# Centring on ScalarE, and the attention's output projection in three f16 passes

## The diff under test

The output projection took the transposed attention (f32) times `wo_sb` (f32, with the gate's eight columns beside the 256). It now takes f16 halves, scaled by 16 and by 256, in the three passes of `PASSES`. ACT's copy out of PSUM writes the high half, and a new DVE instruction in the same bank writes the low half. `split_weights`, run once by DVE in step 0, makes the halves of the weights. The two DVE instructions that read the product become `scalar_tensor_tensor`, since they also undo the scales. Centring moves from DVE to ACT, for which POOL makes one more product before its power and one after it.

```diff
+SCALE_A, SCALE_O = 16.0, 256.0
...
+        wo_parts = carve("a", P, DT * WO_COLS).bitcast(F16).rearrange("p (s t n) -> p s t n", s=2, t=DT)
-        attT = carve("b", P, DT, T)
+        attT_parts = carve("b", P, DT * T).bitcast(F16).rearrange("p (s j t) -> p s j t", s=2, j=DT)
...
             def routed_factor(st):
...
                 pool.tensor_tensor(var2, mv2[:, 1:2], eps_two, ALU.add).then_inc(ln2_var, 1)
-                pool.wait_ge(ln2_var, b + 1)
+                pool.tensor_tensor(minus_mean2, mv2[:, 0:1], minus_one, ALU.mult).then_inc(ln2_var, 1)
+                pool.wait_ge(ln2_var, 2 * (b + 1))
                 pool.tensor_tensor(ln2, var2, minus_half, ALU.pow).then_inc(ln2_rstd, 1)
+                pool.wait_ge(ln2_rstd, b + 1)
+                pool.tensor_tensor(shift2, minus_mean2, ln2, ALU.mult).then_inc(ln2_shift, 1)
...
-                nc.scalar.activation(attT, tail_bank[:, 0:DT * T].rearrange("p (j t) -> p j t", j=DT),
-                                     ACT.Copy).then_inc(attT_copied, 1)
+                nc.scalar.activation(attT_parts[:, 0], tail_bank[:, 0:DT * T].rearrange("p (j t) -> p j t", j=DT),
+                                     ACT.Copy, scale=SCALE_A).then_inc(attT_copied, 1)
+
+            def centre(st):                                   # ACT, ahead of copy_factor
+                b, par = st.batch(3), st.parity(3)
+                act.wait_ge(ln2_shift, b + 1)
+                nc.scalar.activation(row_tile[par][:, 0:D], row_tile[par][:, D:], ACT.Identity, bias=shift2, scale=ln2
+                                     ).then_inc(centred_ready, 1)
...
                     if st.exists(2):                          # scores, quad 2
-                        pe.wait_ge(attT_copied, st.batch(2) + 1)
+                        pe.wait_ge(attT_low_ready, st.batch(2) + 1)
...
             def project_attention(st):
-                pe.wait_ge(attT_copied, st.batch(2) + 1)
+                pe.wait_ge(attT_low_ready, st.batch(2) + 1)
+                if not st.in_loop and st.batch(2) == 0:
+                    pe.wait_ge(wo_split, 2)
                 for j in range(DT):
-                    mm = pe.matmul(tail_bank[0:T, 0:WO_COLS], attT[:, j, :], wo_sb[:, j, :],
-                                   start=j == 0, stop=j == DT - 1)
+                    for n, (w_part, a_part) in enumerate(PASSES):
+                        mm = pe.matmul(tail_bank[0:T, 0:WO_COLS], attT_parts[:, a_part, j, :], wo_parts[:, w_part, j, :],
+                                       start=j == 0 and n == 0, stop=j == DT - 1 and n == len(PASSES) - 1)
...
-            def centre(st):                                   # DVE, ahead of keys_low(.., 1)
-                dve.wait_ge(ln2_rstd, b + 1)
-                nc.vector.tensor_scalar(row_tile[par][:, 0:D], row_tile[par][:, D:], mv2[:, 0:1], ln2, ALU.subtract,
-                                        ALU.mult).then_inc(centred_ready, 1)
...
+            def attention_low(st):                            # DVE, behind keys_low(.., 1)
+                b = st.batch(2)
+                dve.wait_ge(attT_copied, b + 1)
+                nc.vector.scalar_tensor_tensor(
+                    out=attT_parts[:, 1], in0=tail_bank[:, 0:DT * T].rearrange("p (j t) -> p j t", j=DT), scalar=SCALE_A,
+                    in1=attT_parts[:, 0], op0=ALU.mult, op1=ALU.subtract).then_inc(attT_low_ready, 1)
...
             def add_residual(st):
-                nc.vector.tensor_tensor(row_tile[par][:, D:], tail_bank[0:T, 0:D], x_res[par], ALU.add).then_inc(x1_ready, 1)
+                nc.vector.scalar_tensor_tensor(out=row_tile[par][:, D:], in0=tail_bank[0:T, 0:D],
+                                               scalar=1.0 / (SCALE_A * SCALE_O), in1=x_res[par], op0=ALU.mult, op1=ALU.add
+                                               ).then_inc(x1_ready, 1)
...
-                nc.vector.tensor_tensor(logits, tail_bank[0:T, D:WO_COLS], logits, ALU.add).then_inc(gate_added, 1)
+                nc.vector.scalar_tensor_tensor(out=logits, in0=tail_bank[0:T, D:WO_COLS], scalar=1.0 / (SCALE_A * SCALE_O),
+                                               in1=logits, op0=ALU.mult, op1=ALU.add).then_inc(gate_added, 1)
                 nc.vector.bn_stats(st2, row_tile[par][:, D:]).then_inc(ln2_stats, 1)
                 wait_apart(dve, ln2_stats, b + 1, dve_passed)
+                wait_apart(dve, ln2_shift, b, dve_passed)
                 nc.vector.bn_aggr(mv2, st2).then_inc(ln2_mean, 1)
...
+                    dve.wait_ge(wo_gate_copied, 1)            # DVE, step 0 only
+                    split_weights(wo_loaded, 16, wo_parts, wo_sb, SCALE_O, wo_split)
```

More of the change, by code:

```diff
@@ L205, in build @@
         wv_parts = carve("a", P, DT * D).bitcast(F16).rearrange("p (s t d) -> p s t d", s=2, t=DT)
-        wo_sb = carve("a", P, DT, WO_COLS)
+        wo_sb = arena_w[:, (DIRECT - 2) * W_CHUNK:(DIRECT - 2) * W_CHUNK + DT * WO_COLS].rearrange("p (t n) -> p t n", t=DT)
+        wo_parts = carve("a", P, DT * WO_COLS).bitcast(F16).rearrange("p (s t n) -> p s t n", s=2, t=DT)
         gw_sb = carve("a", P, DT, EXPERTS)
@@ L231, in build @@
         shift1 = carve("a", T, 1)
+        minus_mean2 = carve("a", T, 1)
+        shift2 = carve("a", T, 1)
         row_tile = [carve("a", T, 2 * D) for _ in range(2)]
@@ L365, in build @@
         bk_scaled = sem("bk_scaled")
-        gate_bias_added = sem("gate_bias_added")
         wq_scaled = sem("wq_scaled")
-        bq_scaled = sem("bq_scaled")
         wv_split = sem("wv_split")
@@ L385, in build @@
         x_tail_loaded = sem("x_tail_loaded")
-        mask_cleared = sem("mask_cleared")
         mask_loaded = sem("mask_loaded")
@@ L425, in build @@
         attT_copied = sem("attT_copied")
+        attT_low_ready = sem("attT_low_ready")
+        wo_split = sem("wo_split")
         wo_ready = sem("wo_ready")
@@ L433, in build @@
         centred_ready = sem("centred_ready")
+        ln2_shift = sem("ln2_shift")
         ln2_copied = sem("ln2_copied")
@@ L486, in build @@
         N_CONST_POOL = 2
-        N_MEMSETS = 15
+        N_MEMSETS = 16
         R_KEEP, R_MASK_BIAS, R_MASK_KEYS = 2, 3, 3 + QUADS
@@ L512, in _ @@
             sp.dma_start(b1_rows, b1.rearrange("e (f p) -> (e f) p", p=P)).then_inc(b1_loaded, 16)
-            sp.wait_ge(mask_cleared, 1)
+            sp.wait_ge(const_dve, 1)
             for g in range(QUADS):
@@ L1005, in step @@
                 if st.exists(3):
+                    centre(st)
                     copy_factor(st)
@@ L1033, in _ @@
             normalize_queries(1, 1)
-            act.wait_ge(bq_scaled, 1)
+            act.wait_ge(wq_scaled, 2)
             queries_high(0)
@@ L1499, in _ @@
         def _(dve):
-            dve.memset(mask_rows, 0.0).then_inc(mask_cleared, 1)
+            dve.memset(mask_rows, 0.0).then_inc(const_dve, 1)
             for i in range(2):
@@ L1542, in scale_queries @@
                 nc.vector.tensor_scalar(wq_sb, wq_in, SCALE_Q * DH ** -0.5, None, ALU.mult).then_inc(wq_scaled, 1)
-                nc.vector.tensor_scalar(bq_sb, bq_sb, SCALE_Q * DH ** -0.5, None, ALU.mult).then_inc(bq_scaled, 1)
+                nc.vector.tensor_scalar(bq_sb, bq_sb, SCALE_Q * DH ** -0.5, None, ALU.mult).then_inc(wq_scaled, 1)
             def spread_biases():
@@ L1618, in first_gate_bias @@
                 nc.vector.tensor_tensor(gate_logits[:, 0, :], gate_logits[:, 0, :], gate_bias, ALU.add
-                                        ).then_inc(gate_bias_added, 1)
+                                        ).then_inc(bvo_ready, 1)
             def queries_stats(b, parity, half):
@@ L1656, in spread_maxima @@
                                         ).then_inc(max_rows_ready, 1)
-            def centre(st):
-                b, par = st.batch(3), st.parity(3)
-                dve.wait_ge(ln2_rstd, b + 1)
-                nc.vector.tensor_scalar(row_tile[par][:, 0:D], row_tile[par][:, D:], mv2[:, 0:1], ln2, ALU.subtract,
-                                        ALU.mult).then_inc(centred_ready, 1)
             def divide_heads(st):
@@ L1682, in add_residual @@
                 if not st.in_loop and b == 0:
-                    dve.wait_ge(gate_bias_added, 1)
-                nc.vector.tensor_tensor(logits, tail_bank[0:T, D:WO_COLS], logits, ALU.add).then_inc(gate_added, 1)
+                    dve.wait_ge(bvo_ready, 2)
+                nc.vector.scalar_tensor_tensor(out=logits, in0=tail_bank[0:T, D:WO_COLS], scalar=1.0 / (SCALE_A * SCALE_O),
+                                               in1=logits, op0=ALU.mult, op1=ALU.add).then_inc(gate_added, 1)
                 dve.wait_ge(x1_ready, b + 1)
@@ L1708, in step @@
                     first_gate_bias()
-                if st.exists(3) and (st.in_loop or st.base != B + 2):
-                    centre(st)
+                    dve.wait_ge(wo_gate_copied, 1)
+                    split_weights(wo_loaded, 16, wo_parts, wo_sb, SCALE_O, wo_split)
                 if st.exists(-1):
```

(5 more changed lines are left out.)

## What the kernel has to compute

```python
x = x + mha(q=layernorm(x), k=ctx, v=ctx, mask)      # ... ends in  out @ wo_w + wo_b
xl = layernorm(x)
xn = xl * rsqrt(mean(xl * xl) + 1e-6) * rms_w
top1 = argmax(softmax(xn @ gate_w.T)); score = max(softmax(...))
x = x + score * (silu(xn @ W1[top1] + b1[top1]) @ W2[top1] + b2[top1])
```

## Where the time went without the edit

| | |
|---|---|
| median of 3 runs | 859.08 us (858.43 to 859.79) |
| the profiled execution | 860.71 us, span 858.9 us |
| TensorE busy | 773.1 us (90%) |
| DVE busy | 567.1 us (66%) |
| POOL busy | 523.8 us (61%) |
| ACT busy | 435.9 us (51%) |
| mean granted TensorE clock | 0.961 of full speed |

### Profiler output for the unedited kernel

How to read it: one execution, slowest core, us unless ns; L and a number is a source line. 1 busy time by engine, 2 the same in 40 slices (tenths; PEclk the granted TensorE clock), 3 DMA queues, 4 the chain that set the end, 5 groups by cost and what they waited for, 6 DMA issues and landing times.

```text
span 858.9 us, 27918 instructions
## 1 busy us (share of the span) xinstructions
PE 773.1 (90%) x8480; PEld 549.3 (64%) x8480; DVE 567.1 (66%) x1823; ACT 435.9 (51%) x1032; POOL 523.8 (61%) x753
## 2 busy tenths in 40 slices
PE   4799999999999999999999999982499899989894
PEld 3466666666666666666666666651378778777673
DVE  4767777777777777777777777746456555554442
ACT  3366666666666666666666666551033233322231
POOL 5776777677777777767767767653524454455411
PEclk8799999999999999999999999995599999999997
DMA  5776677767875788678767885723511222122110
GB/s 166 199 195 185 161 201 198 199 156 196 202 200 151 199 209 226 168 210 209 220 175 206 208 226 155 194 73 146 172 54 50 77 81 75 59 85 79 48 32 7
DMA packets 103240, 129.94 MB, mean 151 GB/s; under 512 B 12974, under 2 KB 89800, under 8 KB 102665
## 3 DMA queue, kind: packets, MB, share of 16 engines
q1 hardware_dynamic: 96744, 115.98, 50.5%
q0 software_dynamic: 5600, 12.87, 4.9%
q10 hardware_dynamic: 832, 0.27, 0.1%
HBM read 93.94 MB, written 36.06 MB: 151 GB/s over the span
## 4 chain that ended last, share of the span: by engine, by line
PE 89%; issue 5%; DVE 3%; DMA 1%; ACT 1%; POOL 0%; ACTq 0%; POOLq 0%; DVEq 0%
PE ps L1454 12%; PE ps L1474 12%; PE ps L1244 10%; PE ps L1209 10%; PE ps L1203 9%; PE ps L1260 8%; PE ps L1274 8%; PE ps L1183 5%; PE ps L1295 4%; PE ps L1323 4%; PE ps L1309 2%; PE ps L1298 1%; PE ps L1439 1%; PE ps L1194 1%; PE ps L1316 1%
## 5 line engine op out<-in xcount | busy, mean ns | idle before, releaser
L912 ACT ACTIVATE arena_b<-ps 128x448 f32<-128x448 f32 (+1 forms) x384 | 193.9, 540 | 120.4 <-PE ps L1203 87.6
L1643 DVE CUSTOM_DVE_ANT_0 arena_w<-ps,arena_w 112x375 bf16<-112x375 f32 x256 | 140.3, 548 | 78.1 <-PE ps L1183 73.2
L1070 ACT ACTIVATE arena_b<-ps,b_sb 128x256 f32<-128x256 f32 (+1 forms) x168 | 62.6, 438 | 153.8 <-PE ps L1454 93.5
L1643 DVE CUSTOM_DVE_ANT_0 arena_b<-ps,arena_w 112x375 bf16<-112x375 f32 x256 | 139.9, 546 | 0.0
L1209 PE MATMUL ps<-arena_b,arena_w 128*128 128x448 bf16 x384 | 131.6, 357 | 0.4 <-DVE arena_b L1654 0.4
L1203 PE MATMUL ps<-arena_b 128*128 128x224 f16 x768 | 131.9, 260 | 0.0
L1474 PE MATMUL ps<-arena_w,arena_b 128*128 x840 | 102.5, 274 | 17.6 <-issue 17.2
L1454 PE MATMUL ps<-arena_b,w_parts 128*128 128x256 f16 (+1 forms) x1008 | 108.2, 258 | 3.2 <-issue 2.9
L1474 PEld LDWEIGHTS ps<-arena_w,arena_b 128*128 128x128 f16 x840 | 80.1, 98 | 37.4 <-issue 27.2
L1454 PEld LDWEIGHTS ps<-arena_b,w_parts 128*128 x1008 | 88.8, 98 | 18.1 <-issue 5.0
L1203 PEld LDWEIGHTS ps<-arena_b 128*128 128x128 f16 x768 | 72.6, 98 | 42.5 <-issue 6.5
(11 more groups left out here) (204 smaller groups left out, 1273.7 us busy)
## 6 DMA issues: line engine op xcount, KB each, us to landing
arena_b<-k_spill SPq DMA_DIRECT2D x128, 192.0 KB, 4.0
arena_b<-in_L_ffn_W SPq DMA_DIRECT2D x64, 256.0 KB, 4.8
arena_b<-q_spill SPq DMA_DIRECT2D x128, 112.0 KB, 4.4
k_spill<-arena_b SPq DMA_DIRECT2D x32, 384.0 KB, 2.6
arena_b<-in_ctx SPq DMA_DIRECT2D x32, 375.0 KB, 5.1
arena_w<-in_x SPq DMA_DIRECT2D x64, 112.0 KB, 4.8
q_spill<-arena_w SPq DMA_DIRECT2D x32, 224.0 KB, 2.1
rows<-arena_w SPq DMA_DIRECT2D x32, 224.0 KB, 2.3
```

The costliest lines, as they stand in the source:

```text
L912: nc.scalar.activation(probsT[u % PROB_BUFFERS][0:n], scoreT_bank[c][0:n, 0:QUAD * T], ACT.Exp, scale=1.0 / SCALE_SCORES).then_inc(probs_r ...
L1070: last = nc.scalar.activation(h_act[g % H_BANKS][:, i * n:(i + 1) * n], ps[:, 1 + g % H_BANKS, i * n:(i + 1) * n], ACT.Silu, bias=b1_sb[:, ...
L1643: nc.vector.tensor_tensor_reduce(out=masked_scores[r % 2], in0=shared_bank[r][0:T, 0:S], in1=mask_bias, scale=-1.0, scalar=3.4e38, op0=ALU ...
```

## Expected

TensorE was taken to bound the attention's loop, waiting for DVE in every quarter of a step. Readers' 2.5 us and 1 us for split and drained steps gave 859.1 + 2.5 + 1 = 862.6, taken as 862 us, range 855 to 867.

## On the chip

About level: a run takes 0.35% more time than it did.

| | before | after |
|---|---|---|
| median | 859.4 us (20 runs, 854.9 to 862.2) | 862.53 us (20 runs, 860.3 to 866.2) |
| ratio, after to before | | 1.0035, 95% interval 1.0023 to 1.0048 |
| profiled execution, its span | 860.71 us, 858.9 us | 862.69 us, 861.0 us |
| DVE / ACT / POOL busy | 567.1 / 435.9 / 523.8 us | 557.2 / 450.8 / 535.9 us |

The account below looks back on a forecast made before the run.

Parts of the forecast that it names:

- TensorE saves 0.32 us a batch: Output projection on TensorE: six f16 passes take 0.83 us against 1.15 in f32, 10 us in all, almost none reaching the end.
- The chain begins with the query projection: DVE's chain to the scores of quarter 3 starts at the query projection and reads the output projection without a wait.
- The sign: Wait ahead of the scores: 0.24 us at quarter 3, 0.18 at quarter 2, so DVE is already last by 0.06 us.
- The two readers of the output projection: On DVE, scalar_tensor_tensor form adds 0.05 to 0.12 us a step, 1.5 to 3.5 us over the 29 full steps.
- Centring goes to ACT at no cost: Centring moves from DVE to ACT at places where both have idle time; counted as nothing.
- About 1 us for the split and the low half in the drained steps: Weights' split in step 0 and the low half in the drained end steps, where nothing hides it, add about 1 us.
- The low half comes before the scores of quarter 2 with little room: Low half ahead of quarter 2's scores may hold them now and then; no size given.
- The other side: DVE's chain is not last at quarter 3's scores; most of 0.32 us a batch kept, 850 to 852 us; faster: chance 0.23.

## Afterwards

### Why the time came out as predicted, and where the reasons did not

The main cause of the 3 us is two additions that the change put on DVE's way to what TensorE waits for. One is a wait ahead of `bn_aggr`, the instruction that ends the statistics of the second layer norm, in every step. It widens DVE's idle time there from 0.15 to 0.27 us and the mean step from 17.225 to 17.291 us, 1.7 us from step 3 to step 31; with this wait moved elsewhere the step was 17.221 us, and with the centring alone, the projection and its readers untouched, 17.289. The other is the split of the output weights in step 0, ahead of the keys that TensorE needs next. In four kernels that had it there step 3 started at 69.84 to 71.22 us, and in four without it there, the kernel before and the one with the split in step 1 among them (68.46 and 68.47 us), at 67.99 to 68.53: 1.97 us earlier on average. The profile of the changed kernel (70.29 us) is no measure of its size: of the 2.45 us by which the scores behind the split were late, 1.78 us had been lost before it ran, when TensorE took 2.06 us for matmuls that took it 1.13 us before, and why is open. With both additions moved, step 31 started at 549.18 us against 549.56 before. The moved wait then held the last batch's projection for 4.02 us, so that kernel was no faster than the changed one (865.57 us against 862.3 before on its chip); the two are shown by where the steps start, not by a median that fell.

The forecast of 862 us, against 862.53 measured, owes much to luck: 2.5 us were put on readers that cost nothing, and 1 us on the split and the drained steps; steps 3 to 31 lost 1.7 us to a wait that had no term, and the start 1.8 us in the profiled execution.

Point by point:

- *TensorE saves 0.32 us a batch, 10 us in all, and almost none of it reaches the end, since the scores of quarter 3 already wait for DVE's chain.* Right, and the strongest point. It saved 0.29 us (36.9 to 27.6 us busy over 32 batches), and its wait ahead of those scores grew from 0.24 to 0.51 us. With four of the six new matmuls left out as well, the step stayed at 17.292 us and the wait became 0.96 us. Some of it did arrive ahead of the loop: from step 2 to step 3 it was 16.66 us with the f32 projection, before and with the centring alone, and 16.29 us in all six kernels with the new one.
- *The chain begins with the query projection and does not hang on the output projection.* Right: from ACT's copy of the queries to the scores of quarter 3 it takes 2.01 us before and after. The sign was 0.06 us more of wait there than at the scores of the quarter before.
- *The two readers of the output projection, in scalar_tensor_tensor form, lengthen the chain by 0.05 to 0.12 us a step.* Wrong, and the step of the prediction that failed. They take 0.41 and 0.16 us in both forms. I had compared `gate_of_x`, 0.22 us, with the gate's addition, 0.16 us, and put the difference down to the form; but those two differ in operands as well, and the addition kept its 0.16 us once it had the form. With the readers and the projection back in their old form and only the centring moved, the step was still 17.289 us. The steps grew by 1.7 us in all, inside the 1.5 to 3.5 us that I had given it, by the wait instead. The number was met by a wrong reason.
- *Centring goes to ACT at no cost.* Right for ACT, where idle time takes it, and wrong for what came along: the shared statistics then needed a wait against POOL on DVE, and that wait is the 1.7 us. It stands in the diff, and the prediction gives it no term. It followed DVE's chain as far as the scores of quarter 3, and these did not move; the wait lies behind them, ahead of the row maxima, by which TensorE's next projection is held.
- *About 1 us for the split and the low half in the drained steps.* Mis-sized: step 3 started on average 1.97 us later in the four kernels with the split in step 0 than in the four without it there, and from step 31 to the experts the kernels before and after differ by 0.07 us.
- *The low half comes before the scores of quarter 2 with little room.* Right about the room: the wait there is 0.18 us, as before, but only because the centring has left DVE. With the centring put back on DVE and the projection kept, it was 0.45 us in every second step, and the kernel took 868.9 us.
- *The other side: TensorE's time is kept, and the kernel takes 850 to 852 us.* Refuted: with four of the six matmuls of every projection left out, which takes more off TensorE than the change did, the kernel took 861.68 us.

The changed rows of the profile look like a gain everywhere: TensorE 7.3 us and DVE 12.1 us less busy in 460 us. The Trainium skill, page "Perfetto Trace Analysis", section "Optimization Strategy", advises to find the gaps on the engine in question and the semaphore that each waits for, and then to make that dependency start sooner or end faster. The trace agrees that this is what counts: the 7.3 us of work taken off TensorE, the busiest engine, came back as 27 waits of 0.26 us for L1704, 7.0 us.

### What to carry to other kernels

Before work is taken off the busiest engine, look whether the chain that releases its next wait passes through that work at all; if it begins ahead of it, the saving only lengthens the wait. A semaphore wait that is always satisfied need not be free on an engine whose next instruction others wait for (here it cost 0.12 us), so it belongs where that engine idles; and in a software pipeline the place must be looked at in the drained steps too, where the engine on the other side may be busy with something else. One-time preparation goes where its engine idles, even if that is a step later than its inputs allow. And a mark that moved in one profile is compared with the same mark in several kernels before its cause is named.

### What the runs showed of the hardware

- A second standing wait with its count, ahead of an instruction whose other waits were met, cost DVE 0.12 us (idle 0.15 us before and with the wait moved, 0.27 us after), though the semaphore had been raised in the step before.
- For the same operands and shapes, scalar_tensor_tensor and tensor_tensor took DVE the same time: 0.41 us on 112x256 f32 out of PSUM, 0.16 us on 112x8.
- DVE's `tensor_scalar` on 112x256 f32 in SBUF took 0.57 us in one step and 0.94 us in the next (before), and the split's first half 0.43 us in step 0 and 0.87 us in step 1, in kernels with the same instruction. Its second half, `scalar_tensor_tensor` on 128x528, took 0.71 us in the changed kernel, where POOL idled, and 1.48 us with the wait moved, where POOL ran two `tensor_tensor` of 128x512 in SBUF at the same time; those two took 1.24 and 1.58 us, where they took 1.09 and 1.12 us before. The Trainium skill, page "Advanced Engine Details and Errata", section "Mode Summary", says that the second SBUF port of VectorE is shared with GpSimd, so that instructions of GpSimd and those of VectorE that use both ports block each other. The rows fit in that both engines were slower when they overlapped, but no row tells which ports these instructions used, and no run here took POOL's work away, so it is not shown.
